# Residual sums on another engine, one stage's order, one block of weight work and constant products moved in a single-core language-model tower

## What was changed

Five edits. The two residual sums of each group (x + h, then + the row bias) go from GpSimd to VectorE: the first group's into the projection step behind its gate logits, the second group's into its chunk stage behind the last masked scores. In ORDER the first group's steps X0 4 (the choice) stand ahead of the second group's C1 1 and magnitudes, and three of its hidden products ahead of the second group's last query step and query transposes; the rest of the list is spread anew. The weight parts (nine VectorE instructions) go from stage W into the first chunk step. The squares of the expert stage's norm go from the first expert step to the last chunk step on ScalarE. Constant products are added in some waits and put behind other semaphores in others.

```diff
--- before.py
+++ after.py
@@ -81,8 +81,8 @@
 
 
 ORDER = ("T0 T0 T0 T0 T1 T1 T0 T0 T1 T0 T1 P0 P0 T1 P0 T1 Q0 P0 T1 W0 P0 Q0 P1 Q0 Q0 P1 Q0 Q0 Q0 Q0 P1 C0 P1 "
-         "P1 C0 Q1 C0 Q1 C0 C0 Q1 C0 C0 Q1 C0 C0 X0 Q1 X0 Q1 X0 C1 Q1 X0 X0 Q1 C1 X0 C1 X0 C1 X0 C1 X0 C1 X0 "
-         "C1 X0 C1 X0 C1 X0 X0 X1 X0 X0 X1 X0 X0 X0 X1 X0 X0 X0 X1 X0 X0 X1 X1 X1 X1 X1 X0 X1 X1 X1 X1 X1 X1 "
+         "P1 C0 Q1 C0 Q1 C0 C0 Q1 C0 C0 Q1 C0 C0 X0 Q1 X0 Q1 X0 X0 C1 Q1 X0 X0 X0 X0 Q1 C1 X0 C1 X0 C1 X0 C1 X0 C1 X0 "
+         "C1 X0 C1 X0 C1 X0 X1 X0 X0 X1 X0 X0 X1 X0 X0 X1 X0 X0 X1 X1 X1 X1 X1 X0 X1 X1 X1 X1 X1 X1 "
          "X1 X1 X1 X1 X1 X1 X1 X1 X1 X1").split()
 
 
@@ -249,7 +249,7 @@
         masks_in = [sem(f"masks_in{g}") for g in range(NG)]
         stored = sem("stored")
 
-        dve_step, pool_step = sem("dve_step"), sem("pool_step")
+        dve_step = sem("dve_step")
 
         names = """spin_set pos_set ones_set w1_centred w2_centred out_centred tables_mm tables_set ids_set spread_mm onehot_set neigh_mm neigh_set diag_off
             dist_masked h1_mm h1_copied h1t_mm h1_sq h1_norm hn_mm f_set h2_mm h_set h_mean_mm h_mean_set x_sq x_set
@@ -362,13 +362,6 @@
 
             def project(g):
                 yield
-                pool.wait_ge(S["fused_set"], 1)
-                pool.wait_ge(S["x_set"], g + 1)
-                pool.wait_ge(S["xt_mm"], g + 1)
-                nc.gpsimd.tensor_tensor(v8(x[:, g]), v8(h[:, g]), v8(x[:, g]), ALU.add).then_inc(pool_step, 1)
-                pool.wait_ge(pool_step, g + 1)
-                nc.gpsimd.tensor_tensor(v8(x[:, g]), v8(x[:, g]), rows_bc(row_bias[:, :], 8),
-                                        ALU.add).then_inc(S["hx_set"], 1)
                 yield
                 yield
                 yield
@@ -520,6 +513,8 @@
                 nc.scalar.copy(cc_t[:, :], bank[7][:, :]).then_inc(S["cct_set"], 1)
                 yield
                 yield
+                act.wait_ge(S["h3_set"], g + 1)
+                nc.scalar.activation(sq[:, :, 0:D], v8(h3[:, g]), ACT.Square, scale=D ** -0.5).then_inc(S["x2_sq"], 1)
                 yield
 
             def weights(g):
@@ -530,8 +525,6 @@
                 yield
 
             def experts(g):
-                act.wait_ge(S["h3_set"], g + 1)
-                nc.scalar.activation(sq[:, :, 0:D], v8(h3[:, g]), ACT.Square, scale=D ** -0.5).then_inc(S["x2_sq"], 1)
                 act.wait_ge(S["x2t_mm"], g + 1)
                 nc.scalar.copy(x2_t[:, :], bank[x_bank[g]][:, :]).then_inc(S["x2t_set"], 1)
                 yield
@@ -677,15 +670,18 @@
 
             def project(g):
                 pe.wait_ge(late_in, 16)
+                if g:
+                    pe.wait_ge(S["center_set"], 1)
+                    spin_products(10, 2)
                 pe.wait_ge(S["x_set"], g + 1)
                 if g:
+                    spin_products(2, 2)
                     pe.wait_ge(S["gate_read"], g)
                 for c in range(NC):
                     mm = nc.tensor.transpose(bank[0][:, c * P:(c + 1) * P], pair(x[:, g], c), ident)
                 mm.then_inc(S["xt_mm"], 1)
                 yield
-                if g == 0:
-                    spin_products(3, 2)
+                spin_products(3, 2)
                 pe.wait_ge(S["xt_set"], g + 1)
                 if g:
                     pe.wait_ge(S["st_set"], g)
@@ -704,6 +700,13 @@
                 joint(0, 3)
                 joint(1, 0)
                 yield
+                if g:
+                    pe.wait_ge(S["h1_norm"], NG)
+                    spin_products(4, 6)
+                    pe.wait_ge(S["k_feat"], 2)
+                    spin_products(6, 6)
+                    pe.wait_ge(S["at_arg"], 1)
+                    spin_products(6, 6)
                 pe.wait_ge(S["hop_set"], g + 1)
                 for c in range(NC):
                     nc.tensor.matmul(bank[1][:, c * 8:(c + 1) * 8], hop_g[:, c * P:(c + 1) * P], K["hop2w_bd"],
@@ -810,6 +813,9 @@
                 def outputs(c):
                     if c == 0:
                         pe.wait_ge(S["qtr_set"], 2 * g + 2)
+                    if g == 0 and c >= 2:
+                        pe.wait_ge(S["center_set"], 2 * NG)
+                        spin_products(3, 2)
                     pe.wait_ge(S["s_masked"], 2 * (g * NC + c + 1))
                     if c:
                         pe.wait_ge(S["state_set"], 3 * g + c)
@@ -835,6 +841,8 @@
                     if c < NC - 1:
                         yield
                 yield
+                if g == 0:
+                    spin_products(3, 2)
                 pe.wait_ge(S["comb_sq"], g + 1)
                 for c in range(NC):
                     mm = nc.tensor.matmul(bank[4][:, c * NH_:(c + 1) * NH_], sq_c[:, c * P:(c + 1) * P], K["half_ones"],
@@ -859,10 +867,9 @@
             def experts(g):
                 i = x_bank[g]
                 if g == 0:
-                    pe.wait_ge(S["center_set"], 2 * NG)
-                    spin_products(8, 2)
-                    pe.wait_ge(S["cct_set"], 1)
-                    spin_products(6, 2)
+                    spin_products(4, 2)
+                    pe.wait_ge(S["var_read"], 1)
+                    spin_products(5, 2)
                 pe.wait_ge(S["h3_set"], g + 1)
                 if g == 0:
                     pe.wait_ge(S["gate_read"], NG)
@@ -893,8 +900,6 @@
                     mm.then_inc(S["xp1_mm"], 1)
                 yield
                 if g == 0:
-                    spin_products(4, 2)
-                    pe.wait_ge(S["q_cos"], 2 * NG)
                     spin_products(6, 2)
                     pe.wait_ge(S["first_best"], 1)
                     spin_products(6, 2)
@@ -1047,6 +1052,15 @@
                 link(nc.vector.tensor_scalar(shift[:, 0:1], shift[:, 0:1], 1.0 / D, None, ALU.mult))
                 nc.vector.tensor_scalar(b2c_rows[:, :], K["b2_rows"], shift[:, 0:1], None,
                                         ALU.subtract).then_inc(S["w2_centred"], 1)
+
+            def residual(g):
+                dve.wait_ge(S["fused_set"], 1)
+                dve.wait_ge(S["xt_mm"], g + 1)
+                dve.wait_ge(S["h_set"], g + 1)
+                dve.wait_ge(S["x_set"], g + 1)
+                link(nc.vector.tensor_tensor(v8(x[:, g]), v8(h[:, g]), v8(x[:, g]), ALU.add))
+                nc.vector.tensor_tensor(v8(x[:, g]), v8(x[:, g]), rows_bc(row_bias[:, :], 8),
+                                        ALU.add).then_inc(S["hx_set"], 1)
 
             def mask_batch(b):
                 dve.wait_ge(dist_in[b], 16)
@@ -1092,6 +1106,21 @@
                 nc.vector.tensor_tensor(ksk_bias[:, :], bank[3][:, P:P + 1], K["ksk_b1"], ALU.add)
                 nc.vector.tensor_copy(wk_bd[:, :], bank[3][:, 0:P]).then_inc(S["fold_set"], 1)
 
+            def weight_parts():
+                link(nc.vector.tensor_scalar(outw_g[:, :], K["out_bd"], K["ln_g"], None, ALU.mult))
+                halves = outw_g[:, :].rearrange("p (b d) -> p b d", d=D)
+                link(nc.vector.tensor_reduce(out_mean[:, :], halves, AX_X, ALU.add))
+                nc.vector.tensor_scalar(out_mean[:, :], out_mean[:, :], 1.0 / D, None, ALU.mult).then_inc(S["out_centred"], 1)
+                link(nc.vector.tensor_tensor(shift[:, 0:1], shift[:, 0:1], shift[:, 1:2], ALU.add))
+                dve.wait_ge(S["out_centred"], 1)
+                nc.vector.tensor_tensor(halves, halves, bc(out_mean[:, :], D), ALU.subtract).then_inc(S["out_centred"], 1)
+                dve.wait_ge(S["b2_hi"], 1)
+                nc.vector.tensor_tensor(eb2[picked, D:2 * D], K["e_b2"][picked, :], eb2[picked, 0:D].bitcast(F32),
+                                        ALU.subtract).then_inc(S["b2_lo"], 1)
+                dve.wait_ge(S["w1_hi"], 1)
+                nc.vector.tensor_tensor(w1lo[0:MASK_AT, :], rest_in[0:MASK_AT, :], w1lo[0:MASK_AT, :].bitcast(F32),
+                                        ALU.subtract).then_inc(S["w1_lo"], 1)
+
             def token(g):
                 if g == 0:
                     tok_tables()
@@ -1146,6 +1175,8 @@
                 nc.vector.tensor_tensor(zg[:, g, 0:32].rearrange("p (t h) -> p t h", h=H),
                                         bank[1][:, 0:32].rearrange("p (t h) -> p t h", h=H), rows_bc(K["hop_b2w"], 8), ALU.add)
                 nc.vector.tensor_scalar(zg[:, g, 32:40], bank[1][:, 32:40], K["sg_b2"], None, ALU.add).then_inc(S["zg_set"], 1)
+                if g == 0:
+                    residual(0)
                 joint(2, 3)
                 joint(3, 0)
                 dve.wait_ge(S["tg_set"], g + 1)
@@ -1283,6 +1314,8 @@
                         nc.vector.tensor_tensor(state[:, c], bank[6][:, 0:P], state[:, c - 1],
                                                 ALU.add).then_inc(S["state_set"], 1)
 
+                if g == 0:
+                    weight_parts()
                 yield
                 yield
                 masked(0)
@@ -1291,6 +1324,8 @@
                     masked(c)
```

(15 more changed lines are left out.)

## The program it belongs to

```python
x = layernorm(h)                                  # attention input
...
lnx = (combined - mu) / jnp.sqrt(var + 1e-05) * ln_g + ln_b
attn = x + (lnx @ out_w + out_b)
h = h + attn                                      # the residual sums
x2 = layernorm(h)
gate_scores = x2 @ Wg + bg
_, idx = top_k(gate_scores, 2)                    # the choice
hid = gelu(einsum('td,edh->teh', x2, W1) + b1)
y = einsum('teh,ehd->ted', hid, W2) + b2
h = h + einsum('ted,te->td', y, mask_of(idx))
```

## Where the time went without the edit

| what | value |
|---|---|
| time, median of 3 runs (lowest to highest) | 173.02 us (172.28 to 173.02) |
| profiled execution: its time / its span | 173.25 us / 171.5 us |
| TensorE busy | 147.2 us (86%) |
| VectorE busy | 121.9 us (71%) |
| ScalarE busy | 76.2 us (44%) |
| GpSimd busy | 15.3 us (9%) |
| mean granted TensorE clock, whole span | 0.929 |
| chain of waits by engine | TensorE 56%, VectorE 34%, no visible wait 5%, ScalarE 2% |
| hidden product, first part / second part, mean of one | 453 ns / 395 ns |
| constant products | 67, 19.6 us, 435 ns each |

### Its profile

The page is one execution under the profiler, slowest core; times in us unless marked ns, Lnnn a source line. Parts: engine busy times, 40 slices in busy tenths (PEclk is TensorE's granted clock), DMA queues, the critical chain, the costliest instruction groups (busy, mean ns, idle before and its releaser), DMA issues.

```text
span 171.5 us, 2297 instructions
## 1 busy us (share of the span) xinstructions
PE 147.2 (86%) x781; PEld 86.1 (50%) x781; DVE 121.9 (71%) x350; ACT 76.2 (44%) x127; POOL 15.3 (9%) x41
## 2 busy tenths in 40 slices
PE   5899999999960893998895999577999999899991
PEld 2382565527760320947674654335756545454530
DVE  6999789888598999999898999984422488022102
ACT  2000252469393704774952040716324465645721
POOL 5404000380000710000000000000000000000000
PEclk9999999999995558569999789999999999999999
DMA  4999930300000000000000000000000000002011
GB/s 106 360 426 428 417 137 4 122 0 0 0 0 0 4 0 0 0 4 0 0 4 0 0 0 0 6 0 0 0 0 4 0 0 0 0 4 61 0 31 31
DMA packets 3778, 9.21 MB, mean 54 GB/s; under 512 B 2356, under 2 KB 2484, under 8 KB 3256
## 3 DMA queue, kind: packets, MB, share of 16 engines
q1 hardware_dynamic: 3768, 9.08, 14.1%
HBM read 8.55 MB, written 0.52 MB: 53 GB/s over the span
## 4 chain that ended last, share of the span: by engine, by line
PE 56%; DVE 34%; issue 5%; ACT 2%; POOL 0%; DVEq 0%; ACTq 0%; POOLq 0%
PE bank L940 9%; PE bank L924 6%; PE bank L638 5%; PE bank L925 4%; PE bank L616 3%; DVE q_sc L1247 3%; DVE invpos L1015 2%; PE bank L789 2%; PE bank L629 2%; DVE dist_sb L1238 2%; DVE q_sc L1254 2%; DVE dist_sb L1234 2%; PE bank L701 1%; DVE proj L1134 1%; PE bank L595 1%
## 5 line engine op out<-in xcount | busy, mean ns | idle before, releaser
L566 ACT ACTIVATE hid<-bank 128x512 f32<-128x512 f32 x32 | 17.6, 600 | 20.1 <-PE bank L925 20.0
L582 PE MATMUL bank<-spin 128*128 128x512 bf16 x67 | 19.6, 435 | 4.5 <-POOL spin L327 2.0
L940 PE MATMUL bank<-hid,ffn_sb 128*64 128x512 f32 x64 | 16.4, 611 | 0.0
L1374 DVE TENSOR_TENSOR h<-bank,h 128x256 f32<-128x256 f32 (+1 forms) x5 | 1.8, 367 | 19.4 <-PE bank L951 13.5
L924 PE MATMUL bank<-xp,w1hi 128*128 128x512 f32 x32 | 14.5, 453 | 0.4 <-ACT xp L546 0.4
L582 PEld LDWEIGHTS bank<-spin 128*128 128x128 bf16 x67 | 6.9, 112 | 13.9 <-issue 4.4
L925 PE MATMUL bank<-xp,w1lo 128*128 128x512 f32 x32 | 12.6, 395 | 0.0
L1272 DVE TENSOR_TENSOR dist_sb<-bank,fold_sb 128x256 f32<-128x256 f32 x16 | 6.0, 419 | 7.8 <-PE bank L794 6.9
L924 PEld LDWEIGHTS bank<-xp,w1hi 128*128 128x128 f32 x32 | 6.0, 188 | 7.2 <-issue 4.4
L638 PE MATMUL bank<-dist_sb,neigh 128*64 128x512 f32 x32 | 9.4, 710 | 0.0
L1056 DVE TENSOR_TENSOR dist_sb<-dist_sb,mask_in 128x1024 f32<-128x1024 f32 x8 | 9.2, 1217 | 0.0
(11 more groups left out here) (269 smaller groups left out, 330.7 us busy)
## 6 DMA issues: line engine op xcount, KB each, us to landing
dist_sb<-in_dist SPq DMA_DIRECT2D x4, 1024.0 KB, 11.0
mask_in<-in_mask SPq DMA_DIRECT2D x2, 512.0 KB, 8.1
fold_sb<-in_folded SPq DMA_DIRECT2D x1, 998.0 KB, 10.8
ffn_sb<-in_ffn SPq DMA_DIRECT2D x1, 816.0 KB, 17.7
late_sb<-in_late SPq DMA_DIRECT2D x1, 728.5 KB, 16.2
mask_in<-in_mrows SPq DMA_DIRECT2D x1, 512.0 KB, 3.2
out<-h SPq DMA_DIRECT2D x8, 64.0 KB, 1.7
early_sb<-in_early SPq DMA_DIRECT2D x1, 167.0 KB, 2.2
```

The source lines that it names most:

```text
L566: nc.scalar.activation(hid[:, at % HB], bank[hid_bank[at % 3]][:, :], ACT.Gelu).then_inc(S["hid_set"], 1)
L582: nc.tensor.matmul(bank[i][:, :], spin[:, 0:P], spin[:, :], start=True, stop=True)
L940: mm = nc.tensor.matmul(bank[2][j * D:(j + 1) * D, :], K["e_w2"][:, (e + j) * D:(e + j + 1) * D], hid[:, (at + j) % HB], start=False, stop ...
```

## Expected

VectorE was taken to carry the chain from about 52 to 114 us, then TensorE to the end. Gains 2.4 + 2.2 + 0.2 = 4.8 us, less 0.4: 173.0 - 4.4 = 168.6 us, range 166.2 to 171.4 us.

## Timing with the edit

Faster: a run takes 1.0% less time than it did.

| | before | after |
|---|---|---|
| time, median of 20 runs (lowest to highest) | 172.74 us (171.95 to 173.30) | 170.75 us (169.99 to 172.39) |
| ratio, 95% interval | | 0.990 (0.987 to 0.993) |
| profiled execution: time / span | 173.25 / 171.5 us | 170.32 / 168.6 us |
| GpSimd busy / constant products | 15.3 us / 67 | 8.9 us / 92 |

The change gains 1.0%, about 2.0 us; forecast were 4.4 us. The two profiled spans differ by 2.9 us, but 0.95 us of that lies ahead of everything the change touches on the chain: the second group's x is done at 52.36 us in the trace before and at 51.41 us in the one after (in all traces of this study, at 51.0 to 52.6 us). Positions are therefore compared from that point. Ratios compare undisturbed executions alone, so a ratio can lie off the quotient of the medians.

The account below looks back on a forecast made before the run.

Parts of the forecast that it names:

- weight parts, off 52 us and back at 74 us: VectorE: 2.7 us leave the chain at 52.35 to 55.05 us; 2.2 us charged ahead of the first masked scores.
- residual sums off GpSimd: Second group's scan and product at 56 to 60 us speed up, about 1.9 us; the sums fill VectorE waits.
- order of the choice and hidden products: Choice ahead of second group's magnitudes, three hidden products during query sums: 2.2 us won, less 0.4 us for second group's choice.
- constant products: In TensorE waits they keep the clock up for small stretches: 0.2 us won, nothing lost.
- up to there 2.4 us are won: Gain counted up to the first masked scores, from the weight parts and the residual sums: 2.4 us.
- The 0.4 us taken off for the second group's choice: Second group's choice has fewer first-group steps to hide behind: 0.4 us lost.
- The feared other side: Second group's normalisation and choice lie open on TensorE for 5 us or more: about 174 us; slower by over 0.5%: 0.06.

Follow-up runs that it names:

- a kernel with the other losses mended: Changed kernel with earlier constant products, output-weight half of weight parts behind first group's first projection sums, its query transposes ahead of second group's last projection steps: 167.98 us.

## Looking back

### Why the prediction was wrong

The direction was right, but the gain was counted at 4.4 us and is 2.0 us. That the time still lay inside the range (166.2 to 171.4 us) is luck: two of the four terms had the wrong sign. The change gains because the residual sums leave GpSimd, which alone makes the kernel before 2.1 us faster (ratio 0.988), and because three hidden products run ahead of the second group's query transposes, which is worth 1.3 us by the times with the old order put back. It loses more than half of that again through the weight parts (1.05 us when moved alone) and the constant products (about 0.9 us).

| term | counted | measured alone |
|---|---|---|
| weight parts, off 52 us and back at 74 us | -2.7 + 2.2 = -0.5 us | +1.05 us (moved alone); putting them back makes the changed kernel 1.3 us faster |
| residual sums off GpSimd | -1.9 us | -2.1 us |
| order of the choice and hidden products | -2.2 + 0.4 = -1.8 us | -1.3 us |
| constant products | -0.2 us | about +0.9 us |

- **The step that failed first: the price of the weight parts where they come back.** The weight parts (nine VectorE instructions) moved from behind the second group's x to a place ahead of the first masked scores. The prediction charged 2.2 of their 2.7 us there, because VectorE, the engine that runs them, waited only 0.42 us ahead of those scores; "up to there 2.4 us are won". In the traces 4.6 us are won at the query sums, 1.7 us are left at the first masked product and 0.4 us at the last. The weight parts also delay the second group's centre sums, whose tanh ScalarE starts after a wait of 3.18 us instead of 0.69; the first group's query copies stand behind that tanh in ScalarE's stream, and TensorE idles 2.59 us and then runs the first chunk products with half the clock (granted 0.50 from 81 to 86 us). With the weight parts back alone the changed kernel took 169.98 us against 170.75 us (ratios to before 0.982 and 0.990); with only the query copies put ahead of the tanh it took 169.95 us, by the times not clear of the noise, but with the last masked product 1.6 us sooner in the trace. The waits of one engine were read, and the streams of the two behind it were not.
- **The constant products.** They were counted as free since they fill waits. In a kernel with the other losses mended, those in the second group's projection stage alone made it 1.6 us slower (169.54 against 167.98 us with none of the added ones). They move the clock's fall from about 50 us, where the chain of waits holds 1.1 us of TensorE's work, to between 65 and 75 us, where the projections in front of the scores can be on it; where it lands differs from one execution to the next. Of three traces of that kernel the one with the fall at 65 us takes 114.4 us from the second group's x to the end, as without these products, and the two with the fall at 74 us take 115.9 and 116.5 us. In the changed kernel the cost of 0.9 us is seen in the times, not in its traces, so there its cause is argued from the other kernel and not shown.
- **The order.** The prediction took 0.85 us for a hidden product, the sum of two mean durations that overlap. In a row the three pairs start 0.46 to 0.55 us apart, and the part behind the second group's query transposes became 1.5 us shorter, not 2.2. The 0.4 us taken off for the second group's choice is not there either: TensorE never waits for that choice in any trace.
- **What held.** The scan and the product beside GpSimd were sized right (1.9 us; 3.83 us together before, 1.91 after), and so were the 2.7 us at 52 us, and the choice comes 2.4 us sooner by standing ahead of the second group's magnitudes, though by itself that moved nothing behind it (the query transposes start 0.4 us sooner). The feared other side, an open choice of the second group, did not come.

The four measured terms add up to -1.45 us (1.05 - 2.1 - 1.3 + 0.9), each with an interval of 0.5 to 0.8 us to either side, against -1.7 us by the ratio. The fifth edit, the norm's squares moved on ScalarE, had no term in the prediction and was not run alone.

### What to carry to other kernels

Work put into a wait of one engine is free only if nothing that it delays is waited for by another engine's in-order stream: follow the next instruction on the engine, who waits for its result, and what stands behind that waiter. A small instruction that feeds another engine goes ahead of filler work, and filler goes where both engines wait; here half of it, 1.2 us, fitted into a wait of VectorE in the first group's projection stage and cost nothing. Products that keep the clock up can also postpone its fall into work that counts: here those between the last chunk products cost nothing, those in the projection stage 1.6 us, and ten right in front of the scores ran mostly at half the clock themselves. Judge them by several executions.

### What the runs showed of the hardware

**GpSimd and VectorE took turns.** GpSimd's two residual sums before, and VectorE's scan beside them, in two fences:

```profile
56.87 1.75 POOL L368 TENSOR_TENSOR x<-h,x 128x512 f32<-128x512 f32 x1 [18.96 <-PE bank L684]
58.70 2.06 POOL L370 TENSOR_TENSOR x<-x,row_bias 128x512 f32<-128x512 f32 x1
```

```profile
56.28 1.22 DVE L1188 TENSOR_TENSOR dist_sb<-dist_sb,half_turn 128x1024 f32<-128x1024 f32 x1
57.45 2.26 DVE L1134 TENSOR_TENSOR_SCAN proj<-ones,proj 128x512 f32<-128x512 f32 x1
```

VectorE's sum that had begun before GpSimd's first keeps its 1.22 us. The scan, begun at 57.45 us, ends 1.09 us after GpSimd's first sum ends at 58.62; GpSimd's second sum ends 1.05 us after the scan does; and the product behind the scan, 1.57 us from 59.74 us on, ends 0.55 us after that (0.69 us is all it takes alone). Each looks as if it had waited for the whole instruction of the other. The Trainium skill, SBUF — State Buffer, section "Who interferes with whom", says that a VectorE instruction with two SBUF inputs contends with a GpSimd instruction that reads SBUF, because its second input comes through the read interface that the two share, and that the shared pair is an exclusive lock; the rows agree (the scan took 2.26 us beside GpSimd's sums and 1.22 us without them).

**The start of an execution.** In the trace before, TensorE's first one-hot products took 1.09 us for a pair and in the one after 0.63 us, with nothing changed there, and over all traces the second group's x came at 51.0 to 52.6 us. Single profiled executions of two kernels can so differ by 1.5 us ahead of the change; positions counted from a point behind that stretch compare, spans do not. The seven traces that show the granted clock at 0.50 between 10 and 14 us have the second group's x at 51.0 to 51.4 us, the other thirteen at 51.8 to 52.6 us; what decides between the two is not shown.
